# Group norm, layer norm and their statistics at the front of a two-layer kernel: rows on partitions before, channels on partitions after

## The chip, the cores and the metric

The kernel runs on one core of one Trainium2 chip. The metric is the device time of one launch in microseconds (us): 3701.35 us, the median of three runs (3696.49 to 3702.3).

## The reference

The input x is 256 x 256 tokens of 128 channels in float32. Two layers follow, each on a group norm of its input and each added to it. Only the first part of the first layer matters here:

```
x = x + attention(_gn(x), mask, gamma, beta, Wq, Wk, Wv, Wb, Wg, Wout)   # layer 0
x = x + convolution(_gn(x), ...)                                         # layer 1

def _gn(v, G=32, eps=1e-5):           # 32 groups of 4 channels
    g = v.reshape(B_, H_, W_, G, C_ // G)
    m = mean(g, axis=(1, 2, 4)); s = var(g, axis=(1, 2, 4))   # over all tokens
    return ((g - m) / sqrt(s + eps)).reshape(v.shape)

# inside attention, on z = _gn(x):
zn = (z - mean(z, -1)) * rsqrt(var(z, -1) + 1e-5) * gamma + beta   # over the 128 channels
q, k, v, g = zn @ Wq, zn @ Wk, zn @ Wv, zn @ Wg
bias = transpose(zn @ Wb) + NEG * (~single_mask)     # 4 heads, one number per token and head
```

Attention then runs along each of the 256 rows, with that bias.

## The kernel before, in words

The kernel runs in stages, one after the other. Each is a block in which the engines run their own instruction lists and wait on semaphores; a stage starts when all engines have finished the last one.

- Setup (`setup_stage`, lines 96 to 181): the sync engine (SP) loads the weights, VectorE (DVE) scales the convolution kernels and splits them in two halves.
- Statistics (`stats_stage`, lines 184 to 259): x comes in 8 chunks of 4 MB into two buffers. DVE takes BN_STATS of the 32 groups of each chunk (line 225), then aggregates (line 231), TensorE (PE) averages over the partitions (line 252), ScalarE (ACT) takes the root (line 258). The results `gn_a` and `gn_b`, one factor and one addend per channel, lie along the free dimension.
- Normalising (`norm_stage`, lines 261 to 494): 64 steps of 4 rows, 1024 tokens, with a token on each partition and its channels along the free dimension. GpSimd (POOL) multiplies by `gn_a` (line 309), DVE adds `gn_b` (325), takes the layer norm's statistics (329, 337), POOL forms the reciprocal deviation with four instructions on 128x8 numbers (315 to 320), DVE scales five of the eight token tiles (343) and ACT three (468), PE transposes (362), ACT applies gamma and beta while it copies from PSUM (476) and stores, and PE multiplies by `wb` for the bias with the tokens as weights (371). The tail transposes the bias (459) and adds the mask (437).
- Attention, corner, convolution and output follow. The change touches none of them. Attention starts with the SP load at line 584.

The order of the work around the change is written out by hand: in each step every engine's list holds the instructions of several steps of the data, and semaphores hold them. The lines that set it on DVE:

```
for s in range(RING):
    dve_stats(dve, m * RING + s, s)
    dve_normalise(dve, m * RING + (s - 1), (s - 1) % RING)
    dve_bias(dve, m * RING + (s - 3), (s - 3) % RING)
    dve_moments(dve, m * RING + s, s, False)
```

Of the kernel before, what the change touches and what calls it, by code (L numbers as in the profile page):

```python
# [21 lines left out]
F32 = mybir.dt.float32  # L22
# [8 lines left out]
P = 128  # L31
# [64 lines left out]
def setup_stage(nc, d, b):  # L96

    with ExitStack() as ctx:
# [3 lines left out]
        def sb(name, shape, dt=F32):  # L103
# [12 lines left out]
                                                              ("raw", "peak", "peaks", "flat", "flato"))  # L116
        block = ctx.enter_context(nc.Block())
# [22 lines left out]
        @block.vector  # L140
        def _(dve):
            ch = Chain(dve, chain)
            dve.memset(flat[:, :, :], 0.0).then_inc(flat_ready, 1)
            dve.wait_ge(raw_in, 32)

            ch.step(dve.scalar_tensor_tensor(scaled[:, :, :], raw[:, :, :], -1.0, raw[:, :, :], ALU.mult, ALU.max))
            dve.tensor_reduce(peak[:, :], scaled[:, :, :], AX.X, ALU.max).then_inc(peak_ready, 1)
            dve.wait_ge(w_in, 16 * 11)
            ch.link(dve.tensor_scalar(b["wq"][:, :], b["wq"][:, :], -1.0 / float(DH) ** 0.5, None, ALU.mult))
            dve.wait_ge(peaks_in, 32)  # L150
            ch.step(dve.tensor_reduce(top[:, :], peaks[:, :, :].rearrange("p c k -> p k c"), AX.X, ALU.max))

            ch.step(dve.tensor_scalar(top[:, :], top[:, :], 1e-9, None, ALU.max))
            ch.step(dve.tensor_scalar(power[:, :].bitcast(U32), top[:, :].bitcast(U32), EXPONENT, None, ALU.bitwise_and))
            ch.step(dve.reciprocal(inv[:, :], power[:, :]))
            ch.link(dve.tensor_scalar(b["kscale"][:, :], power[:, 0:2], 1.0 / (XSCALE * KTOP), None, ALU.mult))

            for k in range(2):
                ch.link(dve.tensor_scalar(scaled[:, k, :], raw[:, k, :], inv[:, k:k + 1], KTOP, ALU.mult, ALU.mult))
            dve.wait_ge(chain, ch.n)  # L160
            dve.wait_ge(flat_ready, 1)

            high, low = (flat[:, h, 0:TAPROWS].rearrange("p (t k u) -> p t k u", k=2, u=PITCH)[:, :, :, PITCH - TAPS:PITCH]
                         for h in range(2))
            for k in range(2):
                taps = scaled[:, k, :].rearrange("p (t u) -> p t u", u=TAPS)
                dve.tensor_copy(high[:, :, k, :], taps).then_inc(flat_ready, 1)
                dve.wait_ge(flat_ready, 2 + 2 * k)
                dve.tensor_tensor(low[:, :, k, :], taps, high[:, :, k, :],
                                  ALU.subtract).then_inc(flat_ready, 1)  # L170

        @block.gpsimd
        def _(pool):
            ch = Chain(pool, pool_chain)
            ch.link(pool.memset(b["ident"][:, :], 0.0))
            ch.link(pool.memset(b["mean_w"][:, :], 1.0 / P))
            ch.link(pool.memset(b["half"][:, :], 0.5))
            ch.link(pool.memset(b["pow"][:, :], -0.5))
# [5 lines left out]
def stats_stage(nc, d, b):  # L184

    TOK = N * N // P
    TT = 64
    NT = TOK // TT
    xs = d["x"].rearrange("o h w c -> (o h w c)").rearrange("(p t c) -> p t c", p=P, c=C)
    with ExitStack() as ctx:  # L190
# [5 lines left out]

        xt = [sb(f"st_x{s}", [P, TT, C]) for s in range(2)]
        st = sb("st_st", [P, G, NT, 6])
        mv = sb("st_mv", [P, G, 2])
        me = sb("st_me", [P, 2, G])  # L200
        tot = sb("st_tot", [P, 2, G])
        rs = sb("st_rs", [P, 4, G])
        ps = ctx.enter_context(nc.psum_tensor("st_ps", [P, 2, G], F32))
        loaded = [sem(f"st_loaded{s}") for s in range(2)]
        used, chain, sp_passed = sem("st_used"), sem("st_chain"), sem("st_spp")
        me_ready, sum_ready, var_ready, std_ready = sem("st_me"), sem("st_sum"), sem("st_var"), sem("st_std")
        block = ctx.enter_context(nc.Block())

        @block.sync
        def _(sp):  # L210
            for s in range(2):
                sp.dma_start(xt[s][:, :, :], xs[:, s * TT:(s + 1) * TT, :]).then_inc(loaded[s], 16)
            with sp.Fori(0, NT // 2 - 1) as n:
                for s in range(2):
                    hold(sp, used, n * 2 + s + 1, sp_passed)
                    sp.dma_start(xt[s][:, :, :], xs[:, ds(n * (2 * TT) + (2 + s) * TT, TT), :])\
                        .then_inc(loaded[s], 16)

        @block.vector
        def _(dve):  # L220
            with dve.Fori(0, NT // 2) as n:
                for s in range(2):
                    dve.wait_ge(loaded[s], n * 16 + 16)
                    for g in range(G):
                        last = dve.bn_stats(st[:, g, ds(n * 2 + s, 1), :].rearrange("p a b -> p (a b)"),
                                            xt[s][:, :, g * GC:(g + 1) * GC])
                    last.then_inc(used, 1)
            dve.wait_ge(used, NT)
            ch = Chain(dve, chain)
            for g in range(G):  # L230
                last = dve.bn_aggr(mv[:, g, :], st[:, g, :, :].rearrange("p a b -> p (a b)"))
            ch.step(last)
            ch.link(dve.tensor_copy(me[:, 0, :], mv[:, :, 0]))
            ch.step(dve.tensor_tensor(me[:, 1, :], mv[:, :, 0], mv[:, :, 0], ALU.mult))
            dve.tensor_tensor(me[:, 1, :], me[:, 1, :], mv[:, :, 1], ALU.add).then_inc(me_ready, 1)
            dve.wait_ge(sum_ready, 1)
            ch.step(dve.tensor_copy(tot[:, :, :], ps[:, :, :]))
            ch.step(dve.tensor_tensor(rs[:, 0, :], tot[:, 0, :], tot[:, 0, :], ALU.mult))
            ch.step(dve.tensor_tensor(rs[:, 1, :], tot[:, 1, :], rs[:, 0, :], ALU.subtract))
            dve.tensor_scalar(rs[:, 2, :], rs[:, 1, :], GN_EPS, None, ALU.add).then_inc(var_ready, 1)  # L240
            dve.wait_ge(std_ready, 1)
            ch.step(dve.reciprocal(rs[:, 0, :], rs[:, 3, :]))
            ch.step(dve.tensor_tensor(rs[:, 1, :], tot[:, 0, :], rs[:, 0, :], ALU.mult))

            for t, src, by in ((b["gn_a"], rs[:, 0, :], 1.0), (b["gn_b"], rs[:, 1, :], -1.0), (b["mean0"], tot[:, 0, :], 1.0)):
                ch.link(dve.tensor_scalar(t[:, :].rearrange("p (g c) -> p g c", c=GC),
                                          src.unsqueeze(2).to_broadcast([P, G, GC]), by, None, ALU.mult))

        @block.tensor
        def _(pe):  # L250
            pe.wait_ge(me_ready, 1)
            nc.tensor.matmul(ps[:, :, :].rearrange("p a g -> p (a g)"), b["mean_w"][:, :],
                             me[:, :, :].rearrange("p a g -> p (a g)"), start=True, stop=True).then_inc(sum_ready, 1)

        @block.scalar
        def _(act):
            act.wait_ge(var_ready, 1)
            act.activation(rs[:, 3, :], rs[:, 2, :], ACT.Sqrt).then_inc(std_ready, 1)

def norm_stage(nc, d, b):

    RQ = 4
    T = RQ * WT
    NQ = N // RQ
    TD = 5
    RING = 4
    xv = [d["x"][0].rearrange("r (b t m) c -> t r m b c", t=WT, m=BW // WT)[t] for t in range(WT)]
    with ExitStack() as ctx:  # L270
        def sem(name):
            return ctx.enter_context(nc.semaphore(name))

        def sb(name, shape):
            return ctx.enter_context(nc.sbuf_tensor(name, shape, F32))

        xt = [sb(f"no_x{s}", [P, T, C]) for s in range(RING)]
        xn = [sb(f"no_n{s}", [P, T, C]) for s in range(RING)]
        st = sb("no_st", [P, 2, T, 6])
        mv = sb("no_mv", [P, 2, T, 2])  # L280
        ve = sb("no_ve", [P, 2, T])
        rstd = sb("no_rstd", [P, 2, T])
        nmean = sb("no_nmean", [P, 2, T])
        shift = sb("no_shift", [P, 2, T])
# [19 lines left out]
        def pool_scale(pool, n, s, turn, first):  # L304

            pool.wait_ge(loaded[s], turn * (T * 16) + T * 16)
            if not first:
                pool.wait_ge(z_psum, n * 2 - 2 * (RING - 1))
# [1278 lines left out]
```

## Time and profile before

| what | us |
|---|---|
| median of three runs | 3701.35 |
| profiled execution, its own time | 3696.89 |
| its span, first to last instruction | 3695.1 |
| setup, to the first load of the statistics | 20.4 |
| statistics, to the first load of the normalising stage | 135.1 |
| normalising stage, to attention's first load | 637.3 |
| attention and all after it | 637.3 to 3695.1 |

Over the span PE is busy 80%, DVE 68%, ACT 59%, POOL 50%. These are means over stages with different limits. In the normalising stage DVE and POOL are the busiest, in attention PE and ACT, at the end the DMA. The mean granted TensorE clock is 0.958. The times of stages are start times in the timeline.

### The profile page before, as it was taken

What the parts mean: (1) busy time and instruction counts of PE and PEld (TensorE: products, weight loads), DVE (VectorE), ACT (ScalarE), POOL (GpSimd) and SP (SyncE); (2) the same over time, 40 slices, a digit from 0 to 9 for tenths busy, and PEclk for the clock granted to TensorE, in tenths of its full rate; (3) what the DMA queues carried; (4) which work ended last, traced back from release to release, by engine and by line L of the source; (5) the groups of instructions that cost most, each with busy time, mean ns of one, the idle gap of its engine ahead of it and who ended that gap; (6) DMA issues with size and microseconds to landing.
All of it is one profiled execution on the core that took longest, in us unless ns stands there. A gap on an engine that the chain in (4) does not pass through costs nothing. (4 is left out here: it accounts for less than half of the span.)

```text
span 3695.1 us, 100257 instructions
## 1 busy us (share of the span) xinstructions
PE 2942.1 (80%) x28704; PEld 2563.5 (69%) x28704; DVE 2528.2 (68%) x8215; ACT 2190.3 (59%) x5950; POOL 1845.8 (50%) x1899
## 2 busy tenths in 40 slices
PE   0167677999999999999999999908999998935565
PEld 0166666777777777777777777708999898934465
DVE  6899997788888888888888888855555555412222
ACT  0133333888888888888888888814556554512122
POOL 0377775354545454444444444446666666213444
PEclk9999999999999999999999999958999999968899
DMA  7444442233333333333333333348575758266644
GB/s 288 152 146 146 141 139 98 62 77 77 77 77 77 77 77 76 77 76 77 76 77 76 77 76 77 74 110 146 131 174 136 171 134 165 69 245 248 251 185 186
DMA packets 660449, 452.33 MB, mean 122 GB/s; under 512 B 312641, under 2 KB 591662, under 8 KB 653102
## 3 DMA queue, kind: packets, MB, share of 16 engines
q1 hardware_dynamic: 644174, 349.60, 37.3%
q10 hardware_dynamic: 16128, 100.67, 7.1%
q8 instruction: 105, 1.72, 0.2%
q14 instruction: 42, 0.34, 0.0%
HBM read 266.44 MB, written 170.06 MB: 118 GB/s over the span
## 5 line engine op out<-in xcount | busy, mean ns | idle before, releaser
L843 ACT ACTIVATE at_p<-at_p,at_top 128x256 f32<-128x256 f32 x2048 | 1018.6, 499 | 256.7 <-DVE at_top L756 226.4
L756 DVE CUSTOM_DVE_ANT_0 at_p<-at_s,nbias 128x256 f32<-128x256 f32 x2048 | 751.1, 414 | 276.6 <-issue 147.8
L1220 PE MATMUL cv_cp<-cv_tk,cv_xc 128*128 128x96 f16 (+1 forms) x4608 | 693.4, 260 | 97.6 <-DMA cv_xl<-cv_xc 73.2
L1220 PE MATMUL cv_cp<-cv_tk,cv_xl 128*128 128x36 f16 (+1 forms) x4608 | 623.6, 221 | 3.0 <-issue 3.0
L1220 PEld LDWEIGHTS cv_cp<-cv_tk,cv_xc 128*128 128x128 f16 x4608 | 549.5, 157 | 100.5 <-issue 97.6
L886 POOL TENSOR_TENSOR at_rb<-at_rec,half 128x256 f32<-128x256 f32 x256 | 158.3, 618 | 895.4 <-DVE at_rec L771 895.4
L1220 PEld LDWEIGHTS cv_cp<-cv_tk,cv_xl 128*128 128x128 f16 x4608 | 565.5, 154 | 6.8 <-issue 3.3
L676 PE MATMUL at_ptp<-ident,at_p 128*128 128x128 f32 x4096 | 531.5, 273 | 1.8 <-ACT at_pt L851 1.3
L676 PEld LDWEIGHTS at_ptp<-ident,at_p 128*128 128x128 f32 x4096 | 470.8, 141 | 29.3 <-ACT at_p L843 2.6
L843 ACT ACTIVATION_READ_ACCUMULATOR at_p<-at_p,at_top 128x1 f32 x2048 | 386.3, 189 | 0.0
L1196 POOL TENSOR_TENSOR cv_raw<-cv_raw,mean 128x1024 f32<-128x1024 f32 x80 | 240.6, 3007 | 259.3 <-DMA cv_raw<-x_halo 259.3
L661 PE MATMUL at_s<-at_qk 32*128 32x256 f32 x4096 | 293.3, 398 | 85.5 <-ACT at_gate L835 84.4
L765 DVE COPY at_pt<-at_ptp 128x512 f32<-128x512 f32 x512 | 348.8, 681 | 0.8 <-PE at_ptp L676 0.8
L1497 DVE TENSOR_TENSOR ou_res<-ou_res,ou_op 128x512 f32<-128x512 f32 x128 | 88.0, 687 | 341.1 <-POOL ou_res L1433 303.4
L851 ACT ACTIVATE at_pt<-at_ptp 128x512 f32<-128x512 f32 x512 | 295.9, 578 | 2.0 <-PE at_ptp L676 2.0
L1433 POOL TENSOR_TENSOR ou_res<-ou_res,bout 128x512 f32<-128x512 f32 x128 | 165.1, 1290 | 258.8 <-DMA ou_res<-x_rows 258.8
L1477 ACT ACTIVATE ou_ht<-ou_tp,ou_eps 128x512 f32<-128x512 f32 x128 | 88.0, 687 | 335.6 <-PE ou_tp L1456 335.6
L661 PEld LDWEIGHTS at_s<-at_qk 32*128 32x128 f32 x4096 | 197.9, 184 | 126.8 <-issue 125.6
L689 PE MATMUL at_or<-at_pt,at_v 128*32 128x256 f32 x4096 | 274.1, 385 | 1.8 <-ACT at_pt L851 1.3
L1446 PE MATMUL ou_op<-w,ou_ht 128*128 128x128 f32 x1024 | 155.0, 298 | 142.2 <-DVE ou_res L1497 115.0
L362 PE MATMUL no_zp<-ident,no_n 128*128 128x128 f32 x512 | 125.9, 427 | 165.7 <-DVE no_n L343 165.2
L1446 PEld LDWEIGHTS ou_op<-w,ou_ht 128*128 128x128 f32 x1024 | 134.5, 205 | 161.9 <-ACT ou_ht L1477 111.5
(155 smaller groups left out, 6182.0 us busy)
## 6 DMA issues: line engine op xcount, KB each, us to landing
cv_raw<-x_halo SPq DMA_DIRECT2D x80, 512.0 KB, 6.3
st_x<-in_x_dram SPq DMA_DIRECT2D x8, 4096.0 KB, 12.1
no_x<-in_x_dram SPq DMA_DIRECT2D x512, 64.0 KB
zn_transposed<-no_z ACTq DMA_DIRECT2D x64, 512.0 KB, 3.2
at_znt<-zn_transposed SPq DMA_DIRECT2D x256, 128.0 KB, 2.2
at_x<-in_x_dram SPq DMA_DIRECT2D x512, 64.0 KB
x_rows<-at_x SPq DMA_DIRECT2D x512, 64.0 KB
x_halo<-at_x SPq DMA_DIRECT2D x512, 64.0 KB
```

Source lines behind the costliest of these rows:

```text
L661: last = nc.tensor.matmul(s_ps[h][:, j, :], qk[u % RING][lo:lo + DH, 0, j * P:(j + 1) * P], qk[u % RING][lo:lo + DH, 1, :], start=True, st ...
L676: last = nc.tensor.transpose(pt_ps[h % 2][:, k, j * P:(j + 1) * P], probs[s][:, h, j, k * P:(k + 1) * P], b["ident"][:, :])
L689: last = nc.tensor.matmul(or_ps[lo:lo + DH, 0, :], v[u % RING][:, k, lo:lo + DH], pt[u % 2][h][:, k, :], start=(k == 0), stop=(k == WT - 1 ...
L756: last = dve.tensor_tensor_reduce(out=probs[u % 2][:, h, j, :], in0=s_ps[h][:, j, :], in1=b["nbias"][:, j, h, :], scale=1.0, scalar=3.0e38 ...
L765: dve.tensor_copy(pt[u % 2][h][:, :, :], pt_ps[h % 2][:, :, :]).then_inc(pt_odd, 1)
L843: last = act.activation(row, row, ACT.Exp, scale=-1.0, bias=top[u % 2][:, j, h:h + 1], accum_out=tot[u % 2][:, j, h:h + 1])
L851: act.activation(pt[u % 2][h][:, :, :], pt_ps[h % 2][:, :, :], ACT.Copy).then_inc(pt_even, 1)
L886: pool.tensor_tensor(rb[u % 2][:, :, :], rec[u % 2][:, :].unsqueeze(2).to_broadcast([P, WT * HEADS, DH]), b["half"][:, :].rearrange("p (a ...
L1196: pool.tensor_tensor(flat, flat, mean, ALU.subtract).then_inc(centred, 1)
L1220: last = nc.tensor.matmul(to, blocks, taps, start=last is None, stop=(high == 1 and arow == 2 and side == 1))
L1433: pool.tensor_tensor(r[:, :, :], r[:, :, :], bcast_rows(b["bout"][:, :], QW), ALU.add).then_inc(biased, 1)
L1446: last = nc.tensor.matmul(op[i % 2][:, (QW - 1 - j) * C:(QW - j) * C], ht[i % 2][:, j * P:(j + 1) * P], b["w2"][:, :], start=True, stop=True)
```

## The change

Setup and statistics become one stage, `first_stage`. The loads of x go out on ACT's queue at once, into three buffers; DVE takes the statistics chunk by chunk and does the setup's work after the first and after the third chunk. BN_STATS's raw output (two halves each of count, mean, sum of squares) is summed by reductions and products in place of BN_AGGR. Two more small matmuls give the group's numbers by channel on the partitions (`gn_col`). The first two loads of the next stage go out behind the statistics' own.

The normalising stage works by channel, in 128 steps of 2 rows, 512 tokens. Each step: PE transposes x (4 tiles), DVE applies the group norm while it copies from PSUM (`affine`), PE subtracts the mean over channels by a matmul with I - 1/128 (`centre`), ACT squares, PE averages the squares over the channels by a matmul with 1/128 (`variance`), two steps behind the square, ACT takes exp(-0.5 ln(v + eps)), DVE multiplies by gamma and that (`normalise`), POOL adds beta (`shift`). Every fourth step PE forms the bias of four steps with `wbn` (the negated `wb`) as weights and the tokens moving. Bias rows go to memory and come back at the end in the layout that attention wants.

Cut to its core:

```
-def setup_stage(nc, d, b):
+def first_stage(nc, d, b):
...
+            for n in range(NT):
+                dve.wait_ge(loaded[n % RING], n // RING * 16 + 16)
+                for g in range(G):
+                    last = dve.bn_stats(st_[:, g, 2 * n:2 * n + 2, :].rearrange("p a b -> p (a b)"),
+                                        xt[n % RING][:, :, g * GC:(g + 1) * GC])
+                last.then_inc(used, 1)
+                if n == 0:
+                    kernel_peaks()
+                if n == 2:
+                    kernel_parts()
...
+            for n in range(NT):
+                if n >= RING:
+                    act.wait_ge(used, n - (RING - 1))
+                act.dma_start(xt[n % RING][:, :, :], xs[:, n * TT:(n + 1) * TT, :]).then_inc(loaded[n % RING], 16)
+            for k in range(2):
+                act.dma_start(b["nx"][k][:, :, :].rearrange("p j c -> p (j c)"), blocks[k * P:(k + 1) * P, :])\
+                    .then_inc(next_in, 16)
...
+            of = d["bias"].rearrange("h (b t m k) -> t m b h k", t=WT, m=BW // WT, k=N)
+            for j in range(WT):
+                for m in range(BW // WT):
+                    sp.dma_start(b["nbias"][m * WB:(m + 1) * WB, j, :, :], of[j, m]).then_inc(bias_in, 16)
...
+            def transposes(i, u, m):
...
+                if u >= 2:
+                    pe.wait_ge(y_ready, i - 1)
...
+            def centre(i, u):
+                if u % GROUP == 0:
+                    pe.wait_ge(y_ready, i + GROUP)
+                if u >= YC:
+                    pe.wait_ge(z_made, i - (YC - 1))
+                two = y[u // GROUP % 2][:, u % GROUP * RP:(u % GROUP + 1) * RP].rearrange("c r j b -> c (r j b)")
+                nc.tensor.matmul(yc[u % YC][:, :], b["centre"][:, :], two, start=True, stop=True).then_inc(c_done, 1)
+
+            def variance(i, u):
+                pe.wait_ge(sq_ready, i + 1)
+                if u >= 1:
+                    pe.wait_ge(log_ready, i)
+                nc.tensor.matmul(vp[:, :], b["mean_w"][:, :], sq[u % 4][:, :], start=True, stop=True).then_inc(v_done, 1)
...
+            def step(i, u, m):
+                if within(i, u, 0):
+                    transposes(i, u, m)
+                if within(i, u, 5):
+                    centre(i - 5, u - 5)
+                if within(i, u, 7):
+                    variance(i - 7, u - 7)
+                if within(i, u, 11) and (u - 11) % GROUP == GROUP - 1:
+                    bias(i - 11, u - 11, m)
...
+                act.activation(rstd[u % 2][:, :], vp[:, :], ACT.Ln, bias=eps[:, 0:1]).then_inc(log_ready, 1)
+                act.wait_ge(log_ready, i + 1)
+                act.activation(rstd[u % 2][:, :], rstd[u % 2][:, :], ACT.Exp, scale=-0.5).then_inc(r_ready, 1)
+
+            act.preload_act_table_set("natural_log_exp_and_others")
...
+            def affine(i, u):
+                if u >= RING and u % GROUP == 0:
+                    hold(dve, c_done, i - GROUP, dve_passed)
+                dve.wait_ge(t_done, i + 1)
...
+            def step(i, u, m):
+                if within(i, u, 0):
+                    affine(i, u)
+                if within(i, u, 8):
+                    normalise(i - 8, u - 8, m)
```

How the instruction lists move, at three places. First DVE at the very front, before (lines 159 to 169 are the kernel halves, then the branch into the next stage and its loop over BN_STATS at line 225):

```order
L159 TENSOR_SCALAR su_scaled<-su_raw,su_inv 128x49 x2
L167 CAST su_flat<-su_scaled 128x7x7
L169 TENSOR_TENSOR su_flat<-su_scaled,su_flat 128x7x7
L167 CAST su_flat<-su_scaled 128x7x7
L169 TENSOR_TENSOR su_flat<-su_scaled,su_flat 128x7x7
L99 UNCONDITIONAL_BRANCH
L219 UNCONDITIONAL_BRANCH
L221 UNCONDITIONAL_BRANCH
L221 ISA
L225 ISA
L225 BN_STATS st_st<-st_x 128x6
```

and DVE's first instructions after (lines are those of the changed kernel):

```order
L162 MEMSET su_flat 128x324
L198 BN_STATS st_st<-st_x 128x6 x32
L167 SCALAR_TENSOR_TENSOR su_scaled<-su_raw 128x98
L168 TENSOR_REDUCE su_peak<-su_scaled 128x2
L198 BN_STATS st_st<-st_x 128x6 x64
L172 TENSOR_SCALAR wq<-wq 128x128
L174 TENSOR_REDUCE su_top<-su_peaks 128x2
```

The setup's pieces now stand between chunks of BN_STATS, in the same stage. Second, PE in the loop of the normalising stage, before:

```order
L447 ISA
L358 REGISTER_ALU
L362 MATMUL no_zp<-ident,no_n 128x128 x8
L368 REGISTER_ALU
L369 ISA
L371 MATMUL no_bp<-wb,no_z 128x4 x8
```

and PE after, one fourth step and the next one (`no_yc` is the centred tile, `no_vp` the variance, `no_bp` the bias):

```order
L377 MATMUL no_zp<-ident,next_x 128x128 x4
L387 MATMUL no_yc<-no_y,centre 128x512
L393 MATMUL no_vp<-no_sq,mean_w 128x512
L399 REGISTER_ALU
L401 MATMUL no_bp<-no_z,wbn 32x512 x4
L375 REGISTER_ALU
L377 MATMUL no_zp<-ident,next_x 128x128 x4
```

PE's eight narrow bias matmuls per 1024 tokens are gone, and two matmuls of 512 columns per 512 tokens have come. Third, ACT at the entry of that stage, before:

```order
L463 UNCONDITIONAL_BRANCH
L468 ACTIVATE no_n<-no_n,no_shift,no_rstd 128x128 x3
L476 ACTIVATE no_z<-no_zp,beta,gamma 128x512 x2
L479 DMA zn_transposed<-no_z 128x1024
L468 ACTIVATE no_n<-no_n,no_shift,no_rstd 128x128 x3
```

and after (lines 423, 436, 438 are Square, Ln, Exp):

```order
L417 UNCONDITIONAL_BRANCH
L440 ACT_TABLE_LOAD
L423 ACTIVATE no_sq<-no_yc 128x512 x3
L436 ACTIVATE no_r<-no_vp,no_eps 128x512
L438 ACTIVATE no_r<-no_r 128x512
L423 ACTIVATE no_sq<-no_yc 128x512
```

ACT issues no stores any more (SP does), and has one table load at the entry; the list holds no other until attention's.

## Rows read from the trace of the kernel before

**Rows 1.** Busy time of each engine in three stages (setup, normalising, attention).

```profile
core 0: us, PE busy (x) PEld busy (x) DVE busy (x) ACT busy (x) POOL busy (x), PEclk, DMA share, GB/s
0.00:20.40 20.40, 0.00 (x0) 0.00 (x0) 3.21 (x15) 0.03 (x1) 1.58 (x10) 1.00 0.25 41
142.00:614.00 472.00, 316.36 (x1467) 310.81 (x1468) 432.19 (x1510) 174.75 (x310) 343.78 (x315) 1.00 0.42 138
700.00:2400.00 1700.00, 1618.59 (x15860) 1286.74 (x15858) 1392.49 (x5706) 1453.74 (x4960) 830.26 (x1241) 1.00 0.34 76
```

**Rows 2.** Timeline of the statistics: start, duration, engine, line, operation [idle before].

```profile
20.38 0.81 SPq L212 DMA_DIRECT2D st_x<-in_x_dram  x2
32.72 21.03 DVE L225 BATCH_NORM_STATS2 st_st<-st_x 128x256 f32 x64 [14.87 <-DMA st_x<-in_x_dram]
...
113.08 10.56 DVE L225 BATCH_NORM_STATS2 st_st<-st_x 128x256 f32 x32 [0.72 <-DMA st_x<-in_x_dram]
123.67 7.51 DVE L231 BATCH_NORM_AGGREGATE st_mv<-st_st 128x2 f32<-128x48 f32 x32
...
131.77 0.69 PE L252 MATMUL st_ps<-st_me,mean_w 128*128 128x64 f32 x2 [131.77 <-DVE st_me L235]
...
134.57 0.22 DVE L246 TENSOR_SCALAR mean<-st_tot 128x128 f32<-128x128 f32 x1
```

**Rows 3.** Timeline of the normalising stage: one step, its last one, its end.

```profile
234.57 3.40 DVE L343 TENSOR_SCALAR no_n<-no_n,no_mv,no_rstd 128x128 f32<-128x128 f32 x5 [0.53 <-POOL no_rstd L318]
...
234.77 2.35 POOL L309 TENSOR_TENSOR no_n<-no_x,gn_a 128x1024 f32<-128x1024 f32 x1
...
238.03 1.97 PE L362 MATMUL no_zp<-ident,no_n 128*128 128x128 f32 x8 [2.26 <-DVE no_n L343]
...
242.00 3.40 DVE L343 TENSOR_SCALAR no_n<-no_n,no_mv,no_rstd 128x128 f32<-128x128 f32 x5 [0.53 <-POOL no_rstd L318]
...
614.07 1.37 DVE L343 TENSOR_SCALAR no_n<-no_n,no_mv,no_rstd 128x128 f32<-128x128 f32 x5 [0.54 <-POOL no_rstd L318]
...
637.33 2.80 SPq L584 DMA_DIRECT2D at_znt<-zn_transposed  x4
```

**Rows 4.** Timeline of attention, PE: its first matmuls, then some 20 us later.

```profile
641.59 1.06 PE L629 MATMUL at_s<-at_znt,wk 128*128 128x256 f32 x2
...
642.45 1.06 PE L638 MATMUL at_s<-at_znt,wg 128*128 128x256 f32 x2
...
660.95 1.07 PE L689 MATMUL at_or<-at_pt,at_v 128*32 128x256 f32 x16
...
662.23 1.04 PE L676 MATMUL at_ptp<-ident,at_p 128*128 128x128 f32 x8
...
663.10 0.60 PE L629 MATMUL at_s<-at_znt,wq 128*128 128x256 f32 x2
...
663.54 0.59 PE L629 MATMUL at_s<-at_znt,wk 128*128 128x256 f32 x2
```

**Rows 5.** Groups by line: busy us, mean ns of one, idle before.

```profile
L851 ACT ACTIVATE at_pt<-at_ptp 128x512 f32<-128x512 f32 x512 | 295.9, 578 | 2.0 <-PE at_ptp L676 2.0
L1477 ACT ACTIVATE ou_ht<-ou_tp,ou_eps 128x512 f32<-128x512 f32 x128 | 88.0, 687 | 335.6 <-PE ou_tp L1456 335.6
L765 DVE COPY at_pt<-at_ptp 128x512 f32<-128x512 f32 x512 | 348.8, 681 | 0.8 <-PE at_ptp L676 0.8
L1316 DVE SCALAR_TENSOR_TENSOR cv_h<-cv_cp,kscale,cv_h 128x512 f32<-128x512 f32 x128 | 94.1, 746 | 173.8 <-ACT cv_h L1263 173.6
L1433 POOL TENSOR_TENSOR ou_res<-ou_res,bout 128x512 f32<-128x512 f32 x128 | 165.1, 1290 | 258.8 <-DMA ou_res<-x_rows 258.8
L1273 ACT ACT_TABLE_LOAD x32 | 41.1, 1283 | 0.6
```

**Rows 6.** Timeline, SP's queue: four DMA issues of 64 KB each.

```profile
640.17 2.59 SPq L588 DMA_DIRECT2D at_x<-in_x_dram  x4
```

**Rows 7.** DMA issues: KB each, median us from issue to landing.

```profile
at_znt<-zn_transposed SPq DMA_DIRECT2D x256, 128.0 KB, 2.2
```

More of the change, by code:

```diff
@@ L158, in _, with kernel_peaks @@
[L158 to L170, printed above, removed]
+            def kernel_peaks():
+                dve.wait_ge(raw_in, 32)
+                ch.step(dve.scalar_tensor_tensor(scaled[:, :, :], raw[:, :, :], -1.0, raw[:, :, :], ALU.mult, ALU.max))
+                dve.tensor_reduce(peak[:, :], scaled[:, :, :], AX.X, ALU.max).then_inc(peak_ready, 1)
@@ new lines, in norm_stage, with rows @@
+        b_done, b_read, bias_in, neg_ready = sem("no_b"), sem("no_bread"), sem("no_biasin"), sem("no_neg")
+        eps_ready, log_ready = sem("no_eps"), sem("no_log")
+        sp_passed, pool_passed, dve_passed = sem("no_spp"), sem("no_poolp"), sem("no_dvep")
+        block = ctx.enter_context(nc.Block())
+        def rows(eng, step):
+            lead = 3 * RING
+            turns = (NS - RING - lead) // RING
+            for i in range(lead):
+                step(i, i, 0)
+            with eng.Fori(0, turns) as m:
+                for u in range(RING):
+                    step(m * RING + (lead + u), lead + u, m)
+            for i in range(lead + turns * RING, NS + 14):
+                step(i, i, 0)
@@ new lines, in _, with bias @@
+        @block.tensor
+        def _(pe):
+            def transposes(i, u, m):
+                if u % GROUP == 0 and u >= RING:
+                    pe.wait_ge(loaded[u // GROUP % 2], m * 16 + u // RING * 16)
+                if u >= 2:
+                    pe.wait_ge(y_ready, i - 1)
+                for t in range(JS):
+                    last = nc.tensor.transpose(zp[u % 2][:, t * P:(t + 1) * P], xt[u // GROUP % 2][:, u % GROUP * JS + t, :],
+                                               b["ident"][:, :])
+                last.then_inc(t_done, 1)
+            def centre(i, u):
[10 more added lines that the diff above has]
+                nc.tensor.matmul(vp[:, :], b["mean_w"][:, :], sq[u % 4][:, :], start=True, stop=True).then_inc(v_done, 1)
+            def bias(i, u, m):
+                pe.wait_ge(z_ready, i + 1)
+                if u >= GROUP:
+                    pe.wait_ge(b_read, group(u, m))
+                for g in range(GROUP):
+                    last = nc.tensor.matmul(bp[g * 32:(g + 1) * 32, :], b["wbn"][:, :], zt[(u - (GROUP - 1) + g) % RING][:, :],
+                                            start=True, stop=True, tile_position=(0, g * 32))
+                last.then_inc(b_done, 1)
+            def step(i, u, m):
[7 more added lines that the diff above has]
+                    bias(i - 11, u - 11, m)
+            rows(pe, step)
@@ L230, in _ @@
[L230 to L247, printed above, removed]
@@ L425, in _ @@
+            dve.memset(eps[:, :], LN_EPS).then_inc(eps_ready, 1)
+            rows(dve, step)
             dve.tensor_scalar(negm[:, :].rearrange("p (t m b) -> p t m b", t=WT, b=WB),
@@ new lines, in _, with shift, step @@
+            dve.wait_ge(neg_ready, 1)
+            dve.wait_ge(bias_in, BW * 16)
+            for j in range(WT):
+                dve.tensor_tensor(b["nbias"][:, j, :, :], b["nbias"][:, j, :, :], bcast_rows(negm[:, :], HEADS), ALU.add)
+        @block.gpsimd
+        def _(pool):
+            def shift(i, u):
+                hold(pool, z_made, i + 1, pool_passed)
+                pool.tensor_scalar(zt[u % RING][:, :], zt[u % RING][:, :], b["beta"][:, 0:1], None, ALU.add).then_inc(z_ready, 1)
+            def step(i, u, m):
+                if within(i, u, 8):
+                    shift(i - 8, u - 8)
+            rows(pool, step)
```

436 lines of the change are left out of this document (182 added, 254 removed).

## The prediction

> **What bounds the kernel now.** I read the stage windows first, then the timeline inside the two stages that change. Everything from attention's first load at 637.33 us [rows 3] is the same code before and after, so only the 637.3 us ahead of it can move. That is the first thing to see: the later stages, though long, are no part of the sum.
>
> In the normalising stage DVE is busy 432 of 472 us and POOL 344 [rows 1]. The timeline shows one step of 1024 tokens: the five scale instructions on DVE start at 234.57 and again at 242.00, so a step is 7.43 us [rows 3], or 3.72 us for 512 tokens. Those five take 3.40 us while POOL's 2.35 us product runs beside them, and 1.37 us in the last step where no such product runs [rows 3]. So DVE bounds the stage, and part of its time is blocking between DVE and POOL. PE's rows there say something that matters later: eight transposes take 1.97 us, in attention 1.04 [rows 3, 4]. The granted clock reads 1.00 in both stages [rows 1], yet the first 256-column matmuls of attention start 0.86 us apart and those 20 us later 0.44 us apart [rows 4]. I take the column as unreliable before the first change that it records, and PE as at the low level (1.2 GHz) through the whole normalising stage and at 2.4 GHz in attention. PE's 316 busy us there [rows 1] are slow ones.
>
> In the statistics, the first load is issued at 20.38, BN_STATS starts at 32.72, a chunk takes 10.56 us of DVE, and with the aggregation the stage ends at 134.8 [rows 2].
>
> **First stage, step by step.** The loads go out at about 0.8 us instead of 20.38. The first lands 12.3 us after issue (32.72 - 20.38, [rows 2]); the weights' small loads share the engines, so I set its landing at 14. With three buffers I expect DVE to bound the eight chunks: 8 x 10.56 = 84.5. The setup's DVE work, 3.2 us [rows 1], now lies on this path: 101.7. The round trip of the peaks through memory, a wait in the old setup, hides under chunks 1 and 2 (21 us); if the big loads delay it beyond that, DVE waits, up to perhaps 10 us.
>
> BN_AGGR's 7.51 us [rows 2] go. In their place come four operations on 512 elements, not in the trace; the nearest row is a 512-element copy at 0.68 [rows 5], so 2.7, and five small ones at 0.22 [rows 2], 1.1, with semaphore gaps 4.2. Three small matmuls instead of one at 0.69 [rows 2] come to about 1.7. The rest, from 132.5 to 134.8 before [rows 2], was 2.3; with two more small operations 2.7. The stage ends at 101.7 + 4.2 + 1.7 + 2.7 + 0.3 for the change of block = 111 us, against 135.1. The next stage's first two loads lie behind the last chunk, so its PE need not wait for data at the start.
>
> **A step of the new normalising stage (512 tokens).** PE, at 2.4 GHz: four transposes 0.44 (from 662.23 to 663.10 eight take 0.87); two matmuls of 512 columns at twice 0.435, 0.87 each [rows 4]; and every fourth step the bias, four column tiles of 512 columns side by side. Two such sets of 256 columns took 1.07 in attention [rows 4], so one of 512 is about 1.0, or 0.25 a step. Sum: 0.44 + 0.87 + 0.87 + 0.25 = 2.43.
>
> ACT: Square as the 512-column copy, 0.58; Ln with a bias pointer 0.69; Exp 0.58 [rows 5]; 0.15 for a quarter of the bias copy; 0.1 between Ln and Exp, which waits for it. Sum 2.1. DVE: `affine` is a 512-element read from PSUM with two pointer scalars. The copy has 0.68, the form with one pointer 0.75 [rows 5], so about 0.80; `normalise` 0.75. Sum 1.55. POOL: adding beta to 512 elements, one input; the two-input form takes 1.29 [rows 5], which bounds it from above. SP: per four steps four stores, four bias stores and one load, 9 x 0.65 [rows 6] = 5.9 of about 10 us. So PE is the bound, and all others fit beside it.
>
> The waits: the variance has one PSUM buffer, so PE's next one waits for Ln. That loop is 0.87 + 0.69 + two hops of 0.1 = 1.8, inside the step. `affine` at the start of a group of four waits for `centre` of the step's own PE work (the buffer y turns over), and behind it on DVE is `normalise`, for which the next `centre` waits. PE at such a step: transposes to 0.44, `centre` to 1.31; `affine` 1.5 to 2.3, `normalise` to 3.1; PE wants it at 2.17 + 0.44 = 2.6. That is a stall of 0.5 in four steps, 0.13 each. I take 2.6 a step. Bounds: 2.43 with no stall; 3.1 if all hops come late.
>
> **Does DVE still block POOL?** The rows show 3.40 against 1.37 us with and without POOL beside it [rows 3]; these were SBUF to SBUF operations. The new DVE operations read PSUM and at most one SBUF tensor. No run so far shows this pair of operations; without the rule, DVE and POOL would add to 1.55 + 1.29 = 2.84 a step, the second rival below.
>
> **Filling and draining.** The first five steps on PE are transposes alone at the low clock, 4 x 0.246 = 0.98 each (1.97 / 8, [rows 3]), then two with `centre` at 2 x 0.86 [rows 4]: 5 x 0.98 + 2 x 2.7 = 10.3. 121 steps x 2.6 = 314.6. After PE's last transposes: five steps bound by ACT at 2.0, two of variance and Ln at 1.7, then Exp, `normalise`, `shift`, bias, copy and hops 4.4: 17.8. Four bias stores 4 x 0.65 and landing 2.2 [rows 6, 7], 4.8; the 16 loads back 10.4 + 2.2, 12.6; the mask added on 2 x 1024 elements 4 x 0.68 = 2.7; 0.3. Together 38. Before, from the last step at 614.07 to attention it was 23.3 us [rows 3], so the tail grows.
>
> **Sum.** 111 + 10.3 + 314.6 + 38.2 = 474, against 637.3: 163 us less. The profiled execution took 3696.9 and would take 3534. The median of the runs shown lies 4.5 above it (3701.35), so I forecast 3538, 4.4% faster.
>
> **Rivals.** (1) *DVE and POOL exclude each other, or the loops do not close in a PE step.* The step becomes 2.84 to 3.1, say 3.0; 121 x 0.4 = 48 more: 3586. For it: the 3.40 us rows. Against: PSUM sources. 0.11.
>
> (2) *TensorE stays at its low level*, as it did in the whole stage before, with PE busy two thirds of the time [rows 1, 3]. Then a step is 0.98 + 1.72 + 1.72 + 0.5 = 4.9; 121 x 4.9 = 593, the drain some 7 longer: 111 + 10 + 593 + 45 = 759, 122 more than before: 3823, slower. The point from which this decides: (637.3 - 111 - 10.3 - 38.2) / 121 = 3.95 us a step. Against it: in attention PE is busy 1619 of 1700 us with the same kinds of matmul [rows 1], and is at the high level; the new stage keeps PE without gaps even when slow, as PE bounds it at both levels. 0.04; a clock that changes back and forth, step 3.5, gives 3647, another 0.04.
>
> (3) *A table load between Ln and Exp in each step.* In the convolution, whose ACT code also goes from one to the other, 32 loads of 1.28 us stand ahead of the one at line 1273 [rows 5]. Two a step would make ACT 2.1 + 2.57 = 4.7: 569 + 111 + 10 + 40 = 730, 93 more than before: 3794, slower. The Trainium skill (ScalarE: Activation LUTs, "Table sets: the hidden batching unit") says that one set holds both functions, so that one load is enough. The new instruction list has one load ahead of the loop and none in it, so 0.01.
>
> **How the numbers follow.** Forecast 0.80, rivals 0.11, 0.08 and 0.01. The range 3495 to 3610: below, the step without stall (-21), a drain of 30 (-8) and ten more for the first stage; above, rival (1) with its 3.1 (+60) and a late peaks round trip (+10). About 0.2% (7 us) is what a measurement of this kernel can tell from no change. Faster by more than that: 0.94 (all but the slow cases); within it: 0.01; slower: 0.05.
>
> **What would show it.** In the profile of the changed kernel: BN_STATS from about 14 us and in chunks of 10.6 without gaps but for the setup's pieces; the first transposes at about 111; `centre` and `variance` with 512 columns starting 0.87 apart from their successors; PE busy over 90% of a step of 2.6 us, ACT about 80%, DVE 60%; no table load in the loop; attention's first load near 474. It is wrong if PE waits in each step on DVE or ACT (then the engine that ends last names the loop), if those matmuls take 1.7 us, or if the stage after 474 runs otherwise than before.

## The result, and the profile after

The changed kernel takes 3559.23 us (median of 4 runs, 3555.57 to 3562.27) where the kernel before took 3701.68 in the same set (3696.49 to 3702.3). The ratio is 0.9618, interval 0.9601 to 0.9634: 3.8% faster. Forecast were 3538 us and a range of 3495 to 3610. So the time fell in the range, the sign was right, and the gain was 142 us where 163 had been expected. The profiled execution took 3556.32 us, with a span of 3554.1.

| Stretch (us in the span) | Before | Forecast | After |
|---|---|---|---|
| first stage ends (setup and statistics) | 135.1 | 111 | 132.6 |
| from there to attention's first load | 502.2 | 363 | 361.6 |
| from attention's first load to the end | 3057.8 | 3057.8 | 3059.9 |

The first row ends with the next stage's first instruction. The 21 us that are missing are all in the first row. Here is VectorE in the changed kernel's first stage (start, duration, engine, line, operation, and in brackets the idle time before it and what ended it). It answers to [rows 2].

```profile
13.04 10.56 DVE L198 BATCH_NORM_STATS2 st_st<-st_x 128x6 f32<-128x256 f32 x32 [11.84 <-DMA st_x<-in_x_dram]
...
23.97 21.01 DVE L198 BATCH_NORM_STATS2 st_st<-st_x 128x6 f32<-128x256 f32 x64
66.07 0.23 DVE L172 TENSOR_SCALAR wq<-wq 128x128 f32<-128x128 f32 x1 [21.08 <-DMA mask<-in_mask_dram]
69.55 0.42 DVE L174 TENSOR_REDUCE su_top<-su_peaks 128x2 f32<-128x256 f32 x1 [3.25 <-DMA su_peaks<-peaks]
...
71.84 52.41 DVE L198 BATCH_NORM_STATS2 st_st<-st_x 128x6 f32<-128x256 f32 x160
124.29 0.83 DVE L206 TENSOR_REDUCE st_me<-st_st 128x32 f32<-128x512 f32 x1
...
132.11 0.22 DVE L227 TENSOR_SCALAR mean<-st_tot 128x128 f32<-128x128 f32 x1
```

Three chunks run without waiting. Then VectorE stands still for 21.08 and 3.25 us: line 172 waits for all eleven small loads, and the mask lands last; line 174 waits for the maxima. After that five chunks again run without a gap, and from 124.29 the new aggregation takes 8.0 us. What the mask waited for stands on SP's queue (issues, with start and duration) and in the DMA list of the first 130 us (a queue's packets, MB and share of the engines' time; then issues, with KB and median us from issue to landing):

```profile
5.02 0.45 SPq L143 DMA_DIRECT2D wb<-in_wb_dram  x1
5.51 13.13 SPq L144 DMA_DIRECT2D gamma<-in_gamma_dram  x1
18.69 8.59 SPq L145 DMA_DIRECT2D beta<-in_beta_dram  x1
27.32 9.15 SPq L146 DMA_DIRECT2D bout<-in_bout_dram  x1
36.51 8.66 SPq L147 DMA_DIRECT2D mask<-in_mask_dram  x1
```

```profile
q10 hardware_dynamic: 1440, 35.65, 65.0%
q1 hardware_dynamic: 2304, 0.84, 3.0%
...
st_x<-in_x_dram ACTq DMA_DIRECT2D x8, 4096.0 KB, 18.5
...
wq<-in_wq_dram SPq DMA_DIRECT2D x1, 64.0 KB, 31.9
...
gamma<-in_gamma_dram SPq DMA_DIRECT2D x1, 0.5 KB, 58.2
...
mask<-in_mask_dram SPq DMA_DIRECT2D x1, 32.0 KB, 29.5
```

SP could issue a load only every 8.6 to 9.2 us, and gamma, half a kilobyte, took 58.2 us to land. ScalarE's queue (q10) moved 35.65 MB in 1440 packets, SP's (q1) 0.84 MB in 2304. The windows (busy time of each engine in a stretch) say what filled the DMA engines:

```profile
core 0: us, PE busy (x) PEld busy (x) DVE busy (x) ACT busy (x) POOL busy (x), PEclk, DMA share, GB/s
13.00:45.00 32.00, 0.00 (x0) 0.00 (x0) 31.91 (x98) 0.00 (x0) 0.00 (x0) 1.00 1.01 431
45.00:85.00 40.00, 0.00 (x0) 0.00 (x0) 15.44 (x53) 0.00 (x0) 0.26 (x1) 1.00 0.52 200
...
133.00:457.00 324.00, 307.41 (x1231) 146.64 (x1230) 182.37 (x248) 237.46 (x391) 185.26 (x119) 1.00 0.57 196
```

From 13 to 45 us all 16 engines are full at 431 GB/s, nearly all of it x. The last row is the normalising stage, to be read against the second of [rows 1]: PE is busy 307 of 324 us, 95%, where it had been 316 of 472 with slow matmuls. A stretch of its timeline (PE, VectorE and GpSimd) begins with the first step of a group of four:

```profile
249.59 0.80 DVE L460 TENSOR_SCALAR no_y<-no_zp,gn_col 128x512 f32<-128x512 f32 x1
249.82 1.10 PE L387 MATMUL no_yc<-no_y,centre 128*128 128x512 f32 x2 [0.56 <-DVE no_z L469]
...
252.05 1.02 PE L387 MATMUL no_yc<-no_y,centre 128*128 128x512 f32 x2
...
252.91 1.02 PE L393 MATMUL no_vp<-no_sq,mean_w 128*128 128x512 f32 x2
253.19 0.75 DVE L469 SCALAR_TENSOR_TENSOR no_z<-no_yc,gamma,no_r 128x512 f32<-128x512 f32 x1
253.86 1.06 PE L401 MATMUL no_bp<-no_z,wbn 128*32 128x512 f32 x8
...
254.14 1.56 POOL L492 TENSOR_SCALAR no_z<-no_z,beta 128x512 f32<-128x512 f32 x1 [1.17 <-DVE no_z L469]
...
264.43 1.07 PE L401 MATMUL no_bp<-no_z,wbn 128*32 128x512 f32 x8
```

The bias matmul, once in four steps, starts at 253.86 and again at 264.43: 10.57 us, 2.64 a step. `centre` (line 387) starts 0.86 ahead of `variance` (line 393), for 512 columns, which is TensorE's high level: the later matmuls of [rows 4] take 0.44 for 256. In the whole stretch TensorE stands still once in four steps, 0.56 us, for `normalise`.

### The profile page after: what moved, and what is told of

Same layout as the page of the kernel before. It is cut to its first block and busy times, and to the rows that moved or that the text cites. A ratio compares the mean times of both kernels' runs of the same rounds, so it can differ in the third digit from the quotient of the medians.

```text
span 3554.1 us, 97550 instructions
## 1 busy us (share of the span) xinstructions
PE 2932.8 (83%) x28436; PEld 2381.7 (67%) x28436; DVE 2271.6 (64%) x6897; ACT 2261.7 (64%) x6047; POOL 1697.6 (48%) x1709
## 5 line engine op out<-in xcount | busy, mean ns | idle before, releaser
L492 POOL TENSOR_SCALAR no_z<-no_z,beta 128x512 f32<-128x512 f32 x128 | 199.3, 1563 | 211.7 <-DVE no_z L469 211.7
L1202 POOL TENSOR_TENSOR cv_raw<-cv_raw,xscale 128x1024 f32<-128x1024 f32 x80 | 239.7, 2996 | 15.3 <-POOL cv_raw L1200 15.3
```

The source lines that it names most:

```text
L492: pool.tensor_scalar(zt[u % RING][:, :], zt[u % RING][:, :], b["beta"][:, 0:1], None, ALU.add).then_inc(z_ready, 1)
L1202: pool.tensor_tensor(flat, flat, scale, ALU.mult).then_inc(scaled, 1)
```

## The experiments

**Waits at a group's start, and the first stage.** Four edits of the changed kernel ran beside each other. In the first, ScalarE issues x after the small loads have landed:

```
+            act.wait_ge(raw_in, 32)
+            act.wait_ge(w_in, 16 * 11)
             for n in range(NT):
```

> The changed kernel, with ScalarE's issues of x held until the two tap tables and the eleven small loads have landed. Theory A (the small loads lie behind 12 MB of x; that is the 24.3 us for which VectorE stood still ahead of the weights' first use): the small loads land within 12 us as they did in the kernel before, the first chunk of x lands at about 24, eight chunks of 10.56 and some 3 us of small work end at 111, the closing 8 us make 119 to 120 where the changed kernel has 132.3: 3547 us. Should the maxima's round trip still be slow between loads of x, VectorE waits for it for 3 to 15 us: 3550 to 3562. Theory B (the setup's own chain of loads and round trip lasts as long wherever it stands, x or no x): the first chunk comes 11 us later and the stall stays, the first stage ends at 143: about 3570 us.

Measured: 3556.97 us, ratio to the kernel before 0.9609 (0.9596 to 0.9623). VectorE's timeline of this kernel:

```profile
21.84 10.55 DVE L198 BATCH_NORM_STATS2 st_st<-st_x 128x6 f32<-128x256 f32 x32 [20.64 <-DMA st_x<-in_x_dram]
...
53.60 0.28 DVE L172 TENSOR_SCALAR wq<-wq 128x128 f32<-128x128 f32 x1
63.11 0.42 DVE L174 TENSOR_REDUCE su_top<-su_peaks 128x2 f32<-128x256 f32 x1 [9.23 <-DMA su_peaks<-peaks]
...
125.67 0.22 DVE L227 TENSOR_SCALAR mean<-st_tot 128x128 f32<-128x128 f32 x1
```

Line 172 no longer waits: without x beside them the small loads landed in 1.7 to 3.2 us each. The late start costs 8.8 us, and the wait for the maxima 9.23: their round trip still runs beside x, and its store took 16.1 us and its load 14.1, where the kernel before needed 4.0 and 4.6. The stage ends 6.4 us sooner than in the changed kernel. This is theory A with its slow round trip; B, with the stage's end at 143, falls. The second edit leaves the loads alone and moves their use behind the seventh chunk:

```
-                if n == 2:
+                if n == NT - 2:
                     kernel_parts()
```

> The changed kernel, with the use of the small loads (scaling of wq, scales and kernel parts) after the seventh chunk of statistics in place of the third; the loads are issued as they were. Theory A1 (the loads only need longer, some 60 us, and nothing needs them sooner): no stall, eight chunks without a gap, first stage ends at 108 us instead of 132.3: 3535 us. Theory A2 (they get through only because VectorE's stall lets x pause; with x flowing on they land later, up to the end of x at about 90 us): a stall ahead of the last chunk of up to 10 us remains: 3535 to 3546. Theory B (the work is only moved, the stall comes with it): 3559.

Measured: 3547.65 us, 0.9579 (0.9566 to 0.9592). Seven chunks run without a gap; then, in VectorE's timeline:

```profile
90.05 0.23 DVE L172 TENSOR_SCALAR wq<-wq 128x128 f32<-128x128 f32 x1 [3.17 <-DMA mask<-in_mask_dram]
94.58 0.42 DVE L174 TENSOR_REDUCE su_top<-su_peaks 128x2 f32<-128x256 f32 x1 [4.30 <-DMA su_peaks<-peaks]
...
115.28 0.22 DVE L227 TENSOR_SCALAR mean<-st_tot 128x128 f32<-128x128 f32 x1
```

That is A2, with a remaining wait of 7.5 us: with x flowing on the mask lands at 90 instead of 66, so the small loads get through only as x ends. In the changed kernel VectorE's stall had helped them: it stopped x once the three buffers were full. The fourth of the set puts the setup ahead of the statistics again (VectorE's two setup pieces before the loop, and):

```
+            act.wait_ge(flat_ready, 5)
             for n in range(NT):
```

> The changed kernel, with its setup ahead of the statistics again: ScalarE issues x only when the kernel parts are made, VectorE makes maxima and kernel parts ahead of the first chunk; aggregation, normalising and the early loads of the next stage stay. Theory A (laying the two beside each other costs as much as it hides): setup as in the kernel before ends at about 20.4, first chunk lands at 32.7, eight chunks of 10.56 and the closing 8 us end at 125.5, seven us before the changed kernel's 132.3: 3552 us, faster though nothing overlaps. Theory B (the overlap is worth something as it is, and the changed kernel's stall is of another origin, as its instruction order): 3559 or slower.

Measured: 3553.22 us, 0.9594 (0.9579 to 0.9608). The first chunk starts at 30.94, `mean` is written at 122.61, 9.5 us before the changed kernel's 132.11; attention's first load comes at 484.34 instead of 494.20. That is A, and the overlap, as it was written, cost more than it hid. The third edit is in the normalising step:

```
-                if within(i, u, 0):
-                    affine(i, u)
                 if within(i, u, 8):
                     normalise(i - 8, u - 8, m)
+                if within(i, u, 0):
+                    affine(i, u)
```

> The changed kernel, with VectorE taking a step's normalise ahead of its affine instead of behind it. Theory A (TensorE's wait of 0.56 us at each group of four steps is for the last normalise, which stands behind an affine that waits for TensorE itself): the wait goes, a step falls from 2.63 to about 2.49, 128 steps give 16 to 18 us: 3542. Theory B (TensorE has to wait for something at a group's start in any order, as the affine of the group's last step then comes later): no change, 3557 to 3562. Theory C (normalise waits for the reciprocal deviation and now holds up the affine, which holds up transposes): slower, a step 2.8 to 3.0, 3580 to 3605.

Measured: 3540.2 us, 0.9573 (0.9557 to 0.9588). PE's bias matmuls and one window of this kernel:

```profile
256.14 1.07 PE L401 MATMUL no_bp<-no_z,wbn 128*32 128x512 f32 x8
...
265.91 1.06 PE L401 MATMUL no_bp<-no_z,wbn 128*32 128x512 f32 x8
```

```profile
205.00:255.00 50.00, 50.00 (x207) 24.07 (x206) 30.39 (x42) 39.92 (x68) 31.93 (x21) 1.00 0.66 219
```

Four steps in 9.77 us, 2.44 each, and PE busy 50.00 of 50 us. Theory A holds, with more than its 16 to 18 us: a group of four steps lost 0.80 us, of which the trace shows 0.56 as standing still. The prediction's sum of PE's work in a step, 2.43, is now the step itself. Attention's first load comes at 472.33, 21.9 us sooner.

**The distance and the table.** In the next edit averaging, logarithm and exponential stand one step behind the square (`variance(i - 6, u - 6)` on PE and `reciprocal_std(i - 6, u - 6)` on ScalarE, in place of 7):

> The changed kernel, with the averaging (and the logarithm and exponential after it) one step behind the square instead of two. Theory A (the square ends in the 0.87 us of the step's averaging and 0.44 us of transposes that TensorE has before it needs it, so the second step of distance hides nothing): step 2.63 again, 3555 to 3562. Theory B (ScalarE does logarithm, exponential and the bias copy, 1.9 us, ahead of the square in some steps, so that the square is late and TensorE waits 0.3 to 0.7 us a step): step 2.9 to 3.3, 3595 to 3645.

Measured: 3557.83 us, 0.9619 (0.9597 to 0.964); attention's first load at 492.96, and a step is again 2.63. A: the second step of distance hides nothing. Then ScalarE's table:

```
-            act.preload_act_table_set("natural_log_exp_and_others")
```

> The changed kernel, without ScalarE's own loading of the table that holds both the logarithm and the exponential. The prediction's third rival in full: two table loads of 1.28 us for each step's pair of logarithm and exponential, ScalarE 4.7 us a step, 121 steps: 3794 to 3830 us. The other theory (the loads that are put in by themselves find the table with both, or one load serves many steps): 3557 to 3565, step 2.63.

Measured: 3808.94 us (two runs), 1.0298 (1.0263 to 1.0333). ScalarE in one step of it:

```profile
255.81 1.28 ACT L436 ACT_TABLE_LOAD   x1
257.11 0.69 ACT L436 ACTIVATE no_r<-no_vp,no_eps 128x512 f32<-128x512 f32 x1
257.81 1.28 ACT L438 ACT_TABLE_LOAD   x1
259.11 0.63 ACT L438 ACTIVATE no_r<-no_r 128x512 f32<-128x512 f32 x1
```

Two loads a step, and ScalarE bounds the stage: the logarithm starts at 257.11 and next at 261.54, 4.43 us, and with the bias copy four steps take 18.20, 4.55 each, beside the third rival's 4.7. Left to themselves the loads change the table for each of the two functions, though with the line one load, at 132.61 us, serves both through the whole stage. Attention's first load comes at 742.41: that one line is worth 248 us.

**Both edits, and how far a time can be read.** To put both gains together, the kernel parts went behind VectorE's last sums, beside TensorE's summing over partitions, and `normalise` ahead of `affine`:

```
-                if n == 2:
-                    kernel_parts()
...
             dve.tensor_copy(by_c[:, :, :, :], ...).then_inc(me_ready, 1)
+            kernel_parts()
```

> The changed kernel, with two edits: the kernel parts (scaling of wq, scales, halves of the taps) behind VectorE's last sums, beside TensorE's summing over partitions, and normalise ahead of affine in each step. Theory A (both waits were all that held these two places): eight chunks without a gap from 13.1 end at 98, closing work and parts 9 to 10 us, first stage ends at 107 to 108 instead of 132.3; step 2.44; the attention stage begins at 448 to 450 instead of 494.2; 3513 to 3520 us. Theory B (the loads of x push the small loads out to the end of x, and the parts wait behind the sums all the same): first stage ends at 113 to 115, 3520 to 3527. Theory C (as in the runs on the front alone, some 4 us are given back later): 4 us above A.

Measured: 3516.92 us, 0.9504 (0.9482 to 0.9526). `mean` is written at 105.98, so the first stage ends close to A's 107 and not at B's 113, and attention's first load comes at 444.91, 49.3 us before the changed kernel's. Beside it stood the changed kernel itself:

> The changed kernel, unchanged, timed beside the others of this set. In the first three runs on the front the attention stage began 5.7, 16.6 and 9.9 us sooner than in the changed kernel, and the times fell by 2.3, 11.6 and 6.0 only. Theory A (the 4 us that are missing lie in how the changed kernel happened to be timed): this one reads 3555 to 3557 here. Theory B (a sooner start costs some 4 us later on, in the stage in which the granted clock goes up and down): 3558 to 3560 here.

It read 3566.22 us (3554.5 to 3569.83), above both theories' numbers. So the pair was run once more:

> The kernel with both edits (kernel parts behind the last sums, normalise ahead of affine) once more, beside the changed kernel on the same chip. Its attention stage began 49 us sooner in the trace, its median stood 42 below the changed kernel's first median and 49 below its second. Theory A (what comes behind the attention stage's start scatters by some 10 us from one execution to the next, whichever kernel): 45 to 52 us below the changed kernel in this set, and the time from attention's first load to the end reads anywhere from 3058 to 3071 in both profiles. Theory C (a sooner start gives some 8 us back later): 38 to 43 below, and that time is again near 3070 here and near 3060 in the changed kernel.

> The changed kernel, unchanged, once more, as the other half of the comparison with the kernel of both edits. Theory A: 3555 to 3568, and the time from attention's first load (at 494) to the end anywhere from 3058 to 3071. Theory C: 3555 to 3560, and that time near 3060 once more.

Measured: 3506.8 us, 0.9477 (0.9455 to 0.9499), against 3563.83, 0.9625 (0.9602 to 0.9647): 57 us apart, more than A's 52. From attention's first load to the end the changed kernel's three profiles read 3059.9, 3060.7 and 3071.3 us, the two of the improved kernel 3069.8 and 3058.8. C falls: both means are 3064, and that stretch scatters by 12 us whichever kernel runs. Where, the convolution's matmuls show (count, shortest, median and longest ns, first and last start), in the changed kernel and in its third timing:

```profile
L1224 PE MATMUL cv_cp<-cv_tk,cv_xc x4608: 212/244/437, 2365.0 to 3102.2; 128*128 128x256 f16 x128, 128*128 128x96 f16 x64
```

```profile
L1224 PE MATMUL cv_cp<-cv_tk,cv_xc x4608: 212/244/438, 2365.5 to 3117.5; 128*128 128x256 f16 x128, 128*128 128x96 f16 x64
```

The stage begins within half a microsecond of the same time and lasts 737 us in the one and 752 in the other. For the first-stage edits above, whose medians differ by 2 to 12 us, the place of attention's first load is therefore the better measure: in the three profiles of the changed kernel it reads 494.20, 494.59 and 495.59.

> The kernel of both edits, with the averaging one step behind the square in place of two. Theory A (TensorE is busy without a gap in its step of 2.44, and the square still ends ahead of its averaging): step 2.44 to 2.46, one step less to drain at the end, 0 to 3 us below the kernel of both edits. Theory B (without the slack that the group's wait left, the distance of two is what keeps TensorE from waiting): step 2.6 to 2.8, 20 to 45 us above it.

Measured: 3513.43 us, 0.949 (0.9467 to 0.9512). The bias matmuls start 9.77 us apart, 2.44 a step, and attention's first load comes at 444.16, 1.6 before its neighbour's 445.79. On the step that is A; its median lies 6.6 above the neighbour's, with a convolution of 751 us where that had 739, so times don't tell these two apart.

**Why the small loads were late.** The last run cuts each 4 MB load of x into four of 1 MB, so that a packet of x is a row of 8 KB instead of 32 KB:

```
-                act.dma_start(xt[n % RING][:, :, :], xs[:, n * TT:(n + 1) * TT, :]).then_inc(loaded[n % RING], 16)
+                for a in range(0, TT, TT // 4):
+                    act.dma_start(xt[n % RING][:, a:a + TT // 4, :], xs[:, n * TT + a:n * TT + a + TT // 4, :])\
+                        .then_inc(loaded[n % RING], 16)
```

> The changed kernel, with each 4 MB chunk of x loaded by four DMAs of 1 MB (16 tokens of each partition instead of 64); the bytes, the queue, the order and the place of the kernel parts stay. In the changed kernel ScalarE's queue moved 35.65 MB in 1440 packets and SP's 0.84 MB in 2304; while x ran at 431 GB/s, one 4 MB load in 9.7 us, SP's issues followed each other at 8.6 to 9.2 us, one small load for one load of x. Theory A (the two queues are served packet for packet, and x's packets of 32 KB make each of SP's wait): with 8 KB packets a small load gets through in 2.2 to 2.4 us, the 13 of them in 29 to 31, the mask lands at about 33 and the maxima's round trip ends by 42, ahead of the third chunk's end at 45: no stall, first stage ends at 108, 3535 to 3543 us. Theory B (SP's queue gets what bytes the full engines leave, whatever the packets): small loads land as late as before, first stage at 132, 3556 to 3566 us.

Measured: 3542.81 us, 0.9558 (0.9534 to 0.9583). Its queues, two of its small loads, and VectorE:

```profile
q10 hardware_dynamic: 4896, 35.65, 67.5%
...
gamma<-in_gamma_dram SPq DMA_DIRECT2D x1, 0.5 KB, 24.9
...
mask<-in_mask_dram SPq DMA_DIRECT2D x1, 32.0 KB, 28.9
```

```profile
46.12 0.23 DVE L172 TENSOR_SCALAR wq<-wq 128x128 f32<-128x128 f32 x1
49.38 0.42 DVE L174 TENSOR_REDUCE su_top<-su_peaks 128x2 f32<-128x256 f32 x1 [3.03 <-DMA su_peaks<-peaks]
...
111.96 0.22 DVE L227 TENSOR_SCALAR mean<-st_tot 128x128 f32<-128x128 f32 x1
```

The same bytes in 3.4 times as many packets: the issues of the last two small loads take 2.23 and 2.29 us where they took 9.15 and 8.66, the wait for the mask is gone, and the stage ends at 112.2, some 4 us later than A's 108 (3.03 for the maxima, 0.41 for a chunk, and a start 0.7 later). B falls. The edit also changes the number of loads, so the two queues could as well take turns load by load. The changed kernel's own packets decide that. First the queues from 30 to 32 us, a stretch far shorter than one load of x, then from 60 to 63, when x's buffers fill up:

```profile
q10 hardware_dynamic: 33, 0.82, 95.5%
q1 hardware_dynamic: 33, 0.01, 2.4%
...
q10 hardware_dynamic: 33, 0.56, 43.5%
q1 hardware_dynamic: 1094, 0.24, 37.6%
```

While x runs, each packet of x lets one packet of SP's queue pass; as x stops, the waiting ones pass at once. So a small load's price is a packet of x for each of its packets. By bytes SP's 0.84 MB are 2 us of the engines; by packets, 13 small loads beside loads of x that last 9.7 us (4.19 MB at 431 GB/s) and have as many rows are an estimated 126 us, more than the 78 of x's eight. The Trainium skill (DMA: Bandwidth & Descriptors, "Queues, rings and completion order") says that each DMA engine takes turns between queues at whole packets, of some 9 to 17 descriptors typically. The turns agree with these runs, 8.6 to 9.2 us a load at long packets and 2.2 to 2.3 at short ones; the size does not, as here the turn changes after one row.

## Why the prediction came out as it did, step by step

- **First stage, 111: missed by 21.6 us.** The step that failed is "the weights' small loads share the engines, so I set its landing at 14", together with "the round trip of the peaks hides under chunks 1 and 2 ... up to perhaps 10 us". The first chunk did start at 13.04. But the sharing was charged to x, which lost nothing (12.3 us from issue to the first chunk, as before), where it falls on the small loads: the eleven that line 172 waits for took 29.5 to 59.4 us to land, where they had taken 1.8 to 3.0. And of the two waits in `kernel_parts` only the one for the peaks was given a price; the one for the loads themselves, 21.08 us, had none, though it is the first wait of that function. 21.08 + 3.25 = 24.3 us of standing still; the other terms came out 2.7 us better: the first chunk 1.0 sooner, the chunks 84.0 in all (84.5 forecast), the setup's pieces 2.9 (3.2), 8.1 us from the last chunk to the end of `mean` (4.2 + 1.7 + 2.7 = 8.6), and 0.4 in the sum, which is 110.6 and was rounded up.
- **A step, 2.6: right, 2.64,** in its parts too: `centre` and `variance` 0.86 (0.87), transposes 0.44, bias 1.0 in four steps, `affine` 0.81 (0.80), `normalise` 0.74 to 0.75, Square 0.60 (0.58), logarithm 0.69, exponential 0.63 (0.58). The wait in each group was forecast for the reason that the trace gives, `normalise` behind `affine`, and put at 0.5 us; it shows as 0.56, but taking it away shortened the group by 0.80, to the lower bound of 2.43 as a step of 2.44.
- **GpSimd's bound: wrong, without effect.** The one-input addition of beta was bounded from above by the two-input form's 1.29 us [rows 5]; it takes 1.56, in all 128 executions (1562 to 1567 ns). A form with fewer inputs need not be shorter. At 1.56 of 2.64 us it stays hidden.
- **Filling and draining: 48.5 forecast, about 43 measured** (361.6 in all, less 121 steps at a mean of 2.63). The filling took 7.5 us of the 10.3: the prediction had all seven first steps at the low level, but the clock rose among the transposes of the fifth, and the two steps with `centre` took 2.65 us together, not 5.4. The drain is the longer part as said: VectorE's mask addition waits 15.65 us for the bias to come back, attention's first load is at 494.2. The tail before, with which the prediction compared it, is 18.4 us and not 23.3: the last scale instructions start at 618.92, those at 614.07 are the last but one. The sum does not use this.
- **Rival 1** (exclusion of VectorE and GpSimd; the prediction's paragraph on it says "the second rival" and means this one) did not come: of 128 `normalise`, 33 run for more than half of their time beside GpSimd's addition and take 0.74 us, and so do the 91 that run clear of it. The rule on ports (the Trainium skill, SBUF — State Buffer, "Who interferes with whom") agrees with that. **Rival 2** did not come: `centre` starts 0.86 ahead of `variance` all through the stage, after transposes at the low level (0.85 to 0.93 for four) in the first four steps. The clock column reads 1.00 over both, so reading it as empty before its first change was needed for that. **Rival 3** was kept out by one line: without it the time is 3809 where the rival had 3794.
- **The rest, taken as unchanged: 2.1 us more** (3059.9 against 3057.8), less than its scatter of 12. But attention within it is 5 us longer each time (last section), which the prediction had at nothing.

In total 21.6 - 1.5 + 2.1 = 22 us above the sum, where the two waits alone are 24.3. That the time fell in the range is in part luck: for the step that failed the range allowed ten us, and the rest of the room was meant for a longer step, which did not come.

## What to carry to other kernels

When many small loads run beside large ones, count packets, not bytes: a small load of 128 rows takes about as long as one large load of 128 rows on the other queue, and it can be the last thing that a far engine waits for. Cut the large loads into shorter rows or move the first use of the small ones behind the large; ordering them first alone does not help a later round trip. No run here joins the short rows with the two other edits. In a loop bounded by one engine, look at which of two independent instructions a helper engine takes first: here that order alone was worth 22 us of the stage.

The best of these kernels has the parts behind the sums and `normalise` first: 3506.8 us, 5.2% below the kernel before, and 1.6% below the changed kernel in the same set (3563.83).

## What the runs showed of the hardware

- An issue can hold its engine up: that of gamma kept SP for 13.13 us, where the issues ahead of it took 0.42 to 0.79, and the store of the maxima, behind four such issues, could start only at 45.21, though its data were there at 24.
- Attention's rows, the same code, take 0.3% longer behind the new stage. First and last start of `at_og`, 256 of them, before and after:

```profile
L783 DVE TENSOR_TENSOR at_og<-at_g,at_or x256: 420/420/423, 663.1 to 2407.6; 128x256 f32<-128x256 f32 x128
```

```profile
L787 DVE TENSOR_TENSOR at_og<-at_g,at_or x256: 420/420/423, 519.5 to 2269.3; 128x256 f32<-128x256 f32 x128
```

1744.5 us became 1749.8. All thirteen traces with the new stage read 1749.1 to 1751.4, so this is not their scatter, though there is only one trace of the kernel before. Nothing here says why; it stays open. So does the cause of the convolution's scatter between 737 and 752 us over these traces (741 in the kernel before), of which only the place is shown.
